# Accumulating scatters into two DRAM sums for a mixture of experts, and 1/sqrt by Ln and Exp in place of Sqrt and a reciprocal

**Profile.** One profiled execution on the slowest core, in us unless ns is written; L12 is line 12 of the kernel. 1 busy time (PEld: TensorE's weight loads), 2 busy tenths in 40 slices (PEclk: granted clock), 3 DMA queues, 4 the chain that ended last, 5 costly groups with the idle time before them and its releaser, 6 DMA issues.

```text
span 3036.4 us, 70222 instructions
## 1 busy us (share of the span) xinstructions
PE 2434.4 (80%) x17568; PEld 1967.2 (65%) x17569; DVE 2237.3 (74%) x6860; ACT 1447.3 (48%) x4126; POOL 2018.8 (66%) x2045
## 2 busy tenths in 40 slices
PE   6788888878888888888898888888886567899910
PEld 4566666667677777777777776777764455799910
DVE  6677777777777777777777777777776776677733
ACT  3433333335554544555455554545542443688821
POOL 1477777777777777777777777777776486333356
PEclk8998888889999999999999999999997688999965
DMA  7544444444444444444444444444443211566645
GB/s 180 173 127 123 124 138 137 125 114 113 127 116 124 115 119 117 116 121 119 123 116 117 123 117 121 114 116 122 112 118 99 65 54 34 167 189 188 187 131 144
DMA packets 228145, 378.51 MB, mean 125 GB/s; under 512 B 49639, under 2 KB 165815, under 8 KB 227963
## 3 DMA queue, kind: packets, MB, share of 16 engines
q0 software_dynamic: 92832, 257.12, 31.7%
q1 hardware_dynamic: 122031, 106.73, 11.8%
q10 hardware_dynamic: 13100, 12.90, 1.4%
HBM read 330.31 MB, written 46.27 MB: 124 GB/s over the span
## 4 chain that ended last, share of the span: by engine, by line
PE 45%; issue 20%; DVE 17%; POOL 6%; ACT 6%; DVEq 3%; DMA 2%; ACTq 1%; POOLq 0%; SPq 0%
PE bank L1847 14%; PE bank L2073 5%; POOL G L660 4%; PE bank L1941 4%; PE bank L2090 3%; DVE G L1253 3%; DVE acc L1226 2%; PE bank L1872 2%; PE bank L2036 2%; PE bank L1804 2%; POOL zy L723 2%; DVE S L1213 2%; PE bank L1948 2%; PE bank L1817 2%; ACT L800 2%
## 5 line engine op out<-in xcount | busy, mean ns | idle before, releaser
L660 POOL DMA_INDIRECT G<-feat_d,idx x1712 | 1635.4, 955 | 581.7 <-issue 498.7
L1847 PE MATMUL bank<-G,S 128*125 128x260 f32 x3424 | 952.1, 425 | 143.9 <-DVE acc L1226 138.7
L1847 PEld LDWEIGHTS bank<-G,S 128*125 128x125 f32 x3424 | 668.1, 206 | 276.7 <-DVE acc L1226 156.5
L788 ACT ACTIVATE ST<-bank 125x512 bf16<-125x512 bf16 x428 | 255.6, 597 | 938.0 <-PE bank L1804 928.1
L1253 DVE TENSOR_TENSOR G<-G,bank 128x1024 f32<-128x1024 f32 x428 | 520.7, 1217 | 134.0 <-ACT bank L800 113.9
L1226 DVE TENSOR_TENSOR acc<-bank,acc 125x260 f32 x858 | 366.0, 427 | 228.9 <-issue 154.6
L1213 DVE TENSOR_SCALAR S<-iota,dstt 128x125 bf16<-128x125 f32 x1712 | 388.0, 304 | 2.6 <-issue 2.4
L792 ACT ACTIVATE S<-S 128x500 f32<-128x500 bf16 x428 | 258.9, 605 | 0.2 <-issue 0.2
L1817 PEld LDWEIGHTS bank<-nodep,ST 125*128 125x128 bf16 x5136 | 204.5, 97 | 83.9 <-issue 18.5
L705 POOL DMA_INDIRECT rt<-f_d,pidx x108 | 110.7, 1025 | 190.7 <-DVE pidx L1655 170.4
L1817 PE MATMUL bank<-nodep,ST 125*128 x5136 | 207.6, 167 | 5.2 <-issue 4.1
(11 more groups left out here) (276 smaller groups left out, 4029.3 us busy)
## 6 DMA issues: line engine op xcount, KB each, us to landing
wr<-in_L_ffn_expert_w SPq DMA_DIRECT2D x108, 256.0 KB, 3.0
G<-feat_d,idx POOLq DMA_INDIRECT x1712
y_d<-yo SPq DMA_DIRECT2D x54, 256.0 KB
xm<-xT_d SPq DMA_DIRECT2D x100, 125.0 KB
xT_d<-xT ACTq DMA_DIRECT2D x10, 625.0 KB, 5.0
feat_d<-fe ACTq DMA_DIRECT2D x10, 568.8 KB
xin<-in_x SPq DMA_DIRECT2D x10, 560.0 KB
xr<-in_x SPq DMA_DIRECT2D x50, 112.0 KB
```

The costliest lines, as they stand in the source:

```text
L660: pool.indirect_dma_start(G[:, j, :], None, feat_d, bass.IndirectOffsetOnAxis(ap=idx[:, j:j + 1], axis=0)).then_inc(s_g[bt], 16)
L788: act.activation(ST[0:P, par, :], turned[0:P, 0:BATCH * TE], ACT.Copy).then_inc(s_ste, 1)
L1847: done = pe.matmul(bank[2 + q][0:P, 0:ROW], S[:, bt, j, :], G[:, bt * BATCH + j, :], start=(u == 0), stop=(u == PAIR - 1))
```

**Timings so far.**

| | us |
|---|---|
| time of the profiled execution | 3038.2 |
| its span | 3036.4 |
| busy: TensorE | 2434.4 (80%) |
| busy: VectorE | 2237.3 (74%) |
| busy: GpSimd | 2018.8 (66%) |
| busy: ScalarE | 1447.3 (48%) |
| HBM traffic over the span | 124 GB/s |
| TensorE's last matmul of the expert stage | about 2899 |

**Reference program.**

```python
xn = layernorm(x)
x = x + gnn(xn, src, dst) + mix(xn)

def layernorm_of_mix(x, g, b):
    return (x - mu) * rsqrt(var + 1e-5) * g + b

def ffn(f):                                  # f = layernorm(x)
    probs = softmax(relu(f @ r1 + rb1) @ r2 + rb2)
    top_w, top_i = top_k(probs, 2)
    w = softmax(top_w)                       # 2 weights for each row
    h1 = relu(f @ w1[e] + b1[e]); h2 = relu(h1 @ w2[e] + b2[e])
    return sum over the two e of (h2 @ w3[e] + b3[e]) * w
x = x + ffn(layernorm(x))
```

**Patch.** The routing stage writes beside each row of `f_d` its six gate values (the weight of each chosen expert, zero elsewhere). Rows `acc` go to a first sum `o_d[0]` in DRAM and zeros to a second, `o_d[1]`. Every expert tile takes its gates from the gathered rows, scales its outputs by them, and adds half `u` of its rows to `o_d[u]` by an indirect DMA that accumulates; each scatter waits until the one of the same half of the tile before has landed. The last stage reads both sums in ten groups, adds them and stores. The gathers of outputs, the store to `y_d` and the table of places are gone. Separately, each Sqrt with its reciprocal becomes Ln, then Exp with scale -0.5, and one table set that holds both is loaded ahead of the edges.

```diff
-    y_d = nc.dram_tensor("y_d", (TILES * TS, D), fp32, kind="Internal").ap()
+    o_d = [nc.dram_tensor(f"o{u}_d", (N + 128, D), fp32, kind="Internal").ap() for u in range(SUB)]
...
+            def start_sums(g):
+                sp.wait_ge(q_xf, g + 1)
+                rows_dma(sp, blocks_of(o_d[0], g, P),
+                         acc[:, g * AU * ROW:(g + 1) * AU * ROW].rearrange("p (u n) -> p u n", n=ROW)[:, :, 0:D], q_oi)
...
             for g in range(AR):
                 if 0 < g and g + 1 < AR:
                     load_base(g + 1)
+                rows_dma(sp, blocks_of(o_d[1], g, P), zero[0:P, 0:D].unsqueeze(1).to_broadcast([P, AU, D]), q_oi)
+                start_sums(g)
                 store_rows(g)
...
-            def store_tile(t):
-                sp.wait_ge(p_o, t.n + 1)
-                sp.dma_start(y_d[ds(t.n * TS, TS), :].rearrange("(s p) n -> p s n", p=128), yo[:, t.r2, :, :]
-                             ).then_inc(p_ys[t.r2], 16)
...
+            def load_final(g):
+                b, again = g % len(f_in), g // len(f_in)
+                if again:
+                    sp.wait_ge(f_out[b][0], f_out[b][1] + 32 * again)
+                for h in range(2):
+                    rows_dma(sp, final[:, b, h, :, :], blocks_of(o_d[h], g, P), f_in[b][0])
...
+            def add_rows(t):
+                for u in range(SUB):
+                    pool.wait_ge(p_o, (SUB + 1) * t.n + u + 2)
+                    pool.wait_ge(p_s[u], s_done + 16 * t.n)
+                    settle(pool)
+                    pool.indirect_dma_start(o_d[u], bass.IndirectOffsetOnAxis(ap=oidx[:, t.r2, u:u + 1], axis=0),
+                                            yo[:, t.r2, u, :], None, compute_op=ALU.add).then_inc(p_s[u], 16)
...
-            with pool.Fori(0, (TILES - 4) // 4) as k:
-                for c in range(4, 8):
+            pool.wait_ge(q_oi, f_out[4][1])
+            with pool.Fori(0, (TILES - 5) // 4) as k:
+                for c in range(5, 9):
                     gather_rows(tile_at(4, k, c))
...
+                    add_rows(tile_at(4, k, c - 5))
...
+            act.preload_act_table_set("natural_log_exp_and_others")
...
-                act.activation(zs[:, 20:22], zs[:, 17:20:2], ACT.Sqrt, bias=eps[0:P, :]).then_inc(s_sdm, 1)
+                act.activation(zs[:, 20:22], zs[:, 17:20:2], ACT.Ln, bias=eps[0:P, :]).then_inc(s_sdm, 1)
+                act.wait_ge(s_sdm, i * 2 - 1)
+                act.activation(zs[:, 22:24], zs[:, 20:22], ACT.Exp, scale=-0.5).then_inc(s_sdm, 1)
...
-            def reciprocals(i):
-                dve.wait_ge(s_sdm, i)
-                dve.reciprocal(zs[:, 22:24], zs[:, 20:22]).then_inc(s_rs, 1)
-                dve.wait_ge(s_rs, i + 1)
...
             def rows_low(t):
...
+                at_expert = dve.value_load(tabi[0:1, 0, ds(t.n, 1)], min_val=0, max_val=NE - 1)
...
+                dve.tensor_copy(gc[:, t.r4, :].unsqueeze(2), rt[:, t.r2, :, ds(D + at_expert, 1)]).then_inc(p_g, 1)
...
             def evacuate(t):
...
+                at_column = dve.value_load(tabi[0:1, 1, ds(t.n, 1)], min_val=0, max_val=COLS - SUB)
+                for u in range(SUB):
+                    dve.wait_ge(p_s[u], s_done + 16 * (t.n - 1))
+                dve.tensor_copy(oidx[:, t.r2, :], dest[:, ds(at_column, SUB)]).then_inc(p_o, 1)
...
-                dve.tensor_copy(yo[:, t.r2, :, :].rearrange("p u n -> p (u n)"), bank[3 + t.r2][:, 0:SUB * D]
-                                ).then_inc(p_o, 1)
+                for u in range(SUB):
+                    dve.tensor_scalar(yo[:, t.r2, u, :], bank[3 + t.r2][:, u * D:(u + 1) * D], gc[:, t.r4, u:u + 1],
+                                      None, ALU.mult).then_inc(p_o, 1)
...
+            def add_final(g):
+                b = g % len(f_in)
+                dve.wait_ge(f_in[b][0], f_in[b][1] + 64 * (g // len(f_in) + 1))
+                dve.tensor_tensor(final[:, b, 0, :, :], final[:, b, 0, :, :], final[:, b, 1, :, :], ALU.add
+                                  ).then_inc(p_g, 1)
```

More of the change, by code:

```diff
@@ L137, in gps_layer @@
     xT_d = nc.dram_tensor("xT_d", (NT * 128, 2 * P), fp32, kind="Internal").ap()
-    f_d = nc.dram_tensor("f_d", (N, D), fp32, kind="Internal").ap()
-    y_d = nc.dram_tensor("y_d", (TILES * TS, D), fp32, kind="Internal").ap()
+    f_d = nc.dram_tensor("f_d", (N, D + NE), fp32, kind="Internal").ap()
+    o_d = [nc.dram_tensor(f"o{u}_d", (N + 128, D), fp32, kind="Internal").ap() for u in range(SUB)]
     e3_d = nc.dram_tensor("e3_d", (3, NE * D), bf16, kind="Internal").ap()
@@ L253, in gps_layer @@
         x3l = sb("x3l", [128, NE, 2, D], half, experts)
-        rt = sb("rt", [128, 2, SUB, D], fp32, experts)
+        rt = sb("rt", [128, 2, SUB, D + NE], fp32, experts)
         wr = [sb(f"wr{n}", [128, 2, 2, D], fp32, experts) for n in (1, 2)]
@@ L258, in gps_layer @@
         lists = sb("lists", [128, COLS], i32, experts)
-        place2 = sb("place2", [128, NT, 2], i32, experts)
-        shares = sb("shares", [P, NT, 2], fp32, experts)
+        dest = sb("dest", [128, COLS], i32, experts)
+        spare = sb("spare", [128, 1], fp32, experts)
+        oidx = sb("oidx", [128, 2, SUB], i32, experts)
+        gc = sb("gc", [128, 4, SUB], fp32, experts)
         tri = sb("tri", [128, 128], fp32, experts)
@@ L267, in gps_layer @@
         me = sb("me", [P, AU, D], fp32, routing)
-        fr = sb("fr", [P, 2, AU, D], fp32, routing)
+        fr = sb("fr", [P, 2, AU, D + NE], fp32, routing)
         mfT = sb("mfT", [128, 2, AU * P], fp32, routing)
@@ L278, in gps_layer @@
         rk = sb("rk", [P, AU, NE], fp32, routing)
-        past_e = sb("past_e", [P, NT * 2, NE - 1], fp32, routing)
-        pr2 = sb("pr2", [P, NT * 2], fp32, routing)
-        posa = sb("posa", [P, NT * 2], fp32, routing)
         pr = sb("pr", [P, AU, 2, NE], fp32, routing)
@@ L286, in gps_layer @@
         col = sb("col", [128, COLS], fp32, routing)
+        free = sb("free", [128, COLS], fp32, routing)
         hota = sb("hota", [P, 2 * AU, COLS], fp32, routing)
@@ L301, in gps_layer @@
         yo = sb("yo", [128, 2, SUB, D], fp32, experts)
-        zy = sb("zy", [128, 4, 2, D], fp32, experts)
-        oz = sb("oz", [P, 4, D], fp32, experts)
         experts.close()
@@ L433, in gps_layer @@
         p_o = sem("p_o")
-        p_ys = [sem(f"p_ys{i}") for i in range(2)]
+        p_g = sem("p_g")
+        p_s, s_done = s_tg[0:SUB], 32
+        q_gate = sem("q_gate")
+        q_oi = sem("q_oi")
+        f_in = [(q_ld[0], 32 * (AR // 2)), (q_ld[1], 32 * (AR // 2)), (q_e3, 32), (s_xr, 32 * NT), (s_xs, 32 * NT)]
+        f_out = [(q_fo[0], 32 * (AR // 2)), (q_fo[1], 32 * (AR // 2)), (s_os, 32 * NT), (s_xm, 16 * NT),
+                 (q_oi, 64 * AR + 32)]
+        final = acc[:, 0:len(f_in) * 2 * AU * D].rearrange("p (b h u n) -> p b h u n", h=2, u=AU, n=D)
         p_rt = [sem(f"p_rt{i}") for i in range(2)]
@@ L572, in load_base @@
                 rows_dma(sp, mb[:, g % 2, :, :], blocks_of(base_d, g, P), q_ld[g % 2])
+            def start_sums(g):
+                sp.wait_ge(q_xf, g + 1)
+                rows_dma(sp, blocks_of(o_d[0], g, P),
+                         acc[:, g * AU * ROW:(g + 1) * AU * ROW].rearrange("p (u n) -> p u n", n=ROW)[:, :, 0:D], q_oi)
             def store_rows(g):
                 sp.wait_ge(q_act, 3 * g + 1)
+                sp.wait_ge(q_gate, g + 1)
                 rows_dma(sp, blocks_of(f_d, g, P), fr[:, g % 2, :, :], q_fo[g % 2])
@@ L580, in _ @@
             load_base(1)
+            for o in o_d:
+                sp.dma_start(o[N:N + 128, :], zero[:, 0:D]).then_inc(q_oi, 16)
             for g in range(AR):
@@ L605, in _ @@
                     load_weights(tile_at(2, k, c))
[L606 to L617, removed]
+            def load_final(g):
[4 more added lines that the diff above has]
+                    rows_dma(sp, final[:, b, h, :, :], blocks_of(o_d[h], g, P), f_in[b][0])
+            sp.wait_ge(q_oi, f_out[4][1])
+            for u in range(SUB):
+                sp.wait_ge(p_s[u], s_done + 16 * TILES)
+            for g in range(AR):
+                load_final(g)
         @block.gpsimd
@@ L673, in _ @@
             pool.wait_ge(s_os, 32 * NT)
-            pool.memset(place2[:, :, :], 0).then_inc(s_const, 1)
-            pool.iota(toki[:, :], [[P, NT]], base=0, channel_multiplier=1,
+            pool.iota(spare[:, :], [[1, 1]], base=N + 1, channel_multiplier=1,
+                      allow_small_or_imprecise_dtypes=True).then_inc(s_const, 1)
+            pool.iota(toki[:, :], [[P, NT]], base=1, channel_multiplier=1,
                       allow_small_or_imprecise_dtypes=True).then_inc(s_const, 1)
@@ L702, in gather_rows @@
                 past(pool, p_T, t.n - 1)
+                past(pool, p_g, t.n - 1)
                 settle(pool)
@@ L707, in gather_rows @@
                                             ).then_inc(p_rt[t.r2], 16)
+            def add_rows(t):
[5 more added lines that the diff above has]
```

(95 more changed lines are left out.)

**Outcome.** Faster: a run takes 1.6% less time than it did.

The kernel after the change took 2986.23 us (median of four runs, 2984.55 to 2991.37) where the kernel before took 3036.69 us beside it: a ratio of 0.9844, with a 95% interval of 0.9828 to 0.9859. The forecast was 2952 us in a range of 2895 to 3030. The sign and the range held; the gain is 50 us where 82 were forecast.

The account below looks back on a forecast made before the run. It took GpSimd's gathers to bound the edges, TensorE the expert tiles and DMA transfers the last stage: 3033.6 - 35 (edges) - 12 (routing) + 15 (experts) - 50 (last stage) = 2952 us, range 2895 to 3030.

Parts of the forecast that it names:

- Edges: Edge stage: up to 1.5 us in each of 50 passes from loads and reciprocal, capped by GpSimd's gathers; 35 us off.
- Routing: Routing stage: 19 table loads go, about half in front of normalised rows that TensorE transposes; 12 us off.
- Experts: Expert stage: GpSimd's four indirect DMAs, 5.0 us, stay under TensorE's 5.54 us tile, VectorE sometimes past it; 15 us added.
- the engine that might go past the tile: Expert stage: VectorE, busy 4.0 us a tile, gets about 1.3 us more, near 5.54 us and sometimes past it.
- The rival, scatters that wait for each other: Expert stage: landings of 8.5 us set every tile, 160 us more, kernel about 3097 us; chance of slower 0.12.
- Last stage: After the experts: 100 gathers give way to 19.2 MB in ten groups, 87 us in place of 137; 50 us off.

**Why the prediction was right in its sign and too high in its gain.**

**The main cause of the measured gain is the table loads in the edges.** With Sqrt and its reciprocal put back beside the edges, and the scatters left as they are, the kernel took 3026.4 us in place of 2986.2, so 40 of the 50 us gained were lost again. With Ln and Exp kept and a reciprocal added on VectorE it took 2991.3 us at the ratio of the changed kernel (0.9843 and 0.9844 of the kernel before), so the loads did it. Each of 52 passes had two loads of 1.28 us on ScalarE, and the one back to Exp stood in front of the exponentials that VectorE needed: its wait for them fell from 113.9 to 62.6 us. The Trainium skill, "ScalarE: Activation LUTs", section "Table sets: the hidden batching unit", says that a function of another set costs a load and that one set holds Exp and Ln; this trace agrees, since of 126 loads two are left, both ahead of the edges. The same page's section "What ACT_TABLE_LOAD costs" gives 1283 ns for the load, which is the mean here too, and 1380 ns more for a drain. The traces here show no such gap: before the change a load starts at 1217.54 us, 0.02 us after the function ahead of it has ended, and Sqrt starts 0.01 us after the load.

**Edges: right, forecast 35 us, measured 42.5.** The prediction took up to 1.5 us a pass, 75 us in all, and capped it by GpSimd's gathers, which alone need 2134 us of the stage. The traces fit that reading: GpSimd's waits for sums fell from 81.6 to 35.5 us and those of VectorE for gathered rows rose from 64 to 91 us, so part of what the loads gave back seems to have gone into the next bound; no run made the gathers cheaper to show it. The reciprocal that it counted in was worth nothing that shows.

**Routing: wrong, forecast 12 us, measured 0.5.** The step that failed is that about half of the 19 table loads stand in front of the rows that TensorE transposes, and so cost time. They stand ahead of these rows, but beside the path. In the chain of waits of the kernel before, a group goes from the router's logits through VectorE's choice of the best two experts to the ranks on TensorE and the matmuls of the lists:

```profile
2479.89 0.24 ACT mw L980
...
2480.94 0.45 DVE mw L1528 x5
2481.39 0.03 issue
2481.44 0.09 issue
2481.53 0.78 DVE mi L1532 x6
...
2483.15 0.27 PE bank L2024
```

ScalarE loaded its two tables from 2480.14 to 2483.04 us, while VectorE did this. It then wrote the next group's normalised rows from 2483.43 to 2486.00 us, and TensorE, busy with the list matmuls from 2485.44 to 2492.48 us, took them only after that. Without the loads a group's list matmuls follow the last group's in 20.48 us (2442.77 to 2463.25) where it was 20.53 (2464.91 to 2485.44). The 12.8 MB of additional writes and the four small operations cost nothing either, as forecast. A load in the routing is not free wherever it stands: in the run with Sqrt back in the edges Ln and Exp got a load each, one stood in the chain of waits right in front of the first group's rows, and the routing was 2.6 us longer.

**Experts: the term was mis-sized, forecast 15 us, measured 53.** The forecast priced all four of GpSimd's indirect DMAs in a tile at 1.25 us, from its gathers, and came to 5.0 us under TensorE's 5.54. The gathers took 1.3 us with their gap, but the accumulating scatters 1.65 + 0.3, so the tile takes about 6.5 us: 54 x 0.96 = 52 us. That GpSimd's work on the accumulation is the bound, three runs show. With four sums, where a scatter waits only for the one two tiles back, the time was 2986.2 us, unchanged; with half of the scatters left out it was 2935.5 us; and with all scatters overwriting in place of adding, which cost GpSimd 1.0 us each in place of 1.68, it was 2937.8 us (one run). The last of these brought back 46 of the 53 us of this stage; what the other 7 are stays open. The Trainium skill, "DMA: Bandwidth & Descriptors", section "SWDGE vs HWDGE vs iDMA", says that accumulation in a DMA goes only by GpSimd, which computes its descriptors in software; the traces fit it, as the cost is on GpSimd's own timeline. VectorE, which the forecast had as the engine that might go past the tile, was not the bound: with all its new work and half of the scatters the tile took 5.6 us and TensorE was busy 99% of the time.

**The rival, scatters that wait for each other, was the wrong way for this to fail.** It asked for a landing of 8.5 us. The chain of waits does print a landing as the releaser of the scatters, 4.2 us at a time, but it is that of the other half, for which the program does not wait, and making each scatter wait for the one two tiles back left the time at 2986.2 us. The landing does tell at the very end, where GpSimd has no gathers left to make and waits 1.1 to 2.9 us for one: with that wait moved, the last stage began 8.7 us after the last matmul in place of 10.5.

**Last stage: right in kind, forecast 50 us, measured 60.5.** One hundred gathers at 1.25 us had paced it; now 19.2 MB move at 291 GB/s with a DMA share of 1.01 in 66 us, which is what the prediction's own division gave (66 us at 290 GB/s). It then added 21 us for the landing of the last scatters and the two ends of the pipeline, and this is where it was off: from the last matmul to the first transfer it took 10.5 us, and the 66 us hold the ends of the pipeline too, so the stage took 76.5 us where 87 were forecast. That bandwidth bounds this stage is read from the share; no run took bytes away to test it.

**Taken together**, the expert stage with its scatters gave back 53 of the 60.5 us that the last stage had won. By the run with Sqrt back, the whole rebuild of the expert part is worth about 8 us (ratio 0.9972), and the change of functions in the edge stage is worth 40, of which 2.6 us are the routing's loads that came back with it.

**What to carry to other kernels.**

Price an indirect DMA by its kind on the engine that issues it: here one that accumulates kept GpSimd busy 1.68 us, one that copies 1.0 us, and that difference decided which engine bounds the tile. Where a chain of waits names a DMA's landing and the issuing engine has no gap but its usual one, look in the program whether it waits for that very transfer, suspect the engine, and settle it by moving the wait. Table loads are worth removing where the function behind the load is what another engine waits for; here the same loads beside the path gave nothing.

**What the runs showed of the hardware.**

- An accumulating indirect scatter of 128 rows of 1 KB took 1.62 us of GpSimd in the median (1.56 to 2.11), the same scatter without accumulation 0.99 us, in the same loop.
- Between 2640 and 2840 us the DMA share was 0.74 at 159 GB/s with accumulating scatters and 0.66 at 185 GB/s with overwriting ones: accumulation kept the DMA engines busier for fewer bytes, though not wholly busy in either.
- Ten groups read from two sums and written once, in rows of 1 KB, moved at 291 GB/s with a DMA share of 1.01.
